# Reordering GpSimd's loop work and the first steps behind the loop in a fused attention and expert kernel

### What is the reference?

```python
# layer 1: 16 heads of 8 features, softmax over 257 keys
x = x + xattn(layernorm(x), ctx, ctx, wq, bq, wk, bk, wv, bv, wo, bo)

# layer 2, u = layernorm(x), per batch of 32 tokens
xf = concat([u[:, :1], u[:, 1:] @ WB.T])
xb = concat([u[:, 1:] @ WBf.T, u[:, -1:]])
gamma = sigmoid(xf @ w1.T + xb @ w2.T + b)
x = x + gamma * (xf + xb) + (1 - gamma) * u

# layer 3, per token of layernorm(x)
weights, selected = top_k(inputs @ gate_kernel, 2)
weights = softmax(weights)
# rows sorted by expert, then for each row with its expert e:
hidden = silu(row @ w0[e]) * (row @ w1[e])
out = sum over both choices of weight * (hidden @ wo[e])
x = x + out
```

### What does the change do?

It moves work within each engine's program. In GpSimd's loop the expert count and the edges of the mixing come ahead of the spreading factors, the residual goes to the second turn, the queries of a tile are masked in the second turn (those of the second tile in the fourth), and the root of the output statistics comes behind them. Behind the loop the values of the last batch are weighed ahead of the first slot tile's transposition; the seventh tile's turning and the sixth tile's ranks come ahead of the first slot tile's products, and the mixing of the seventh tile follows one step earlier. The seventh tile's turned features use bank 2 in place of bank 7.

```diff
--- before.py
+++ after.py
@@ -621,27 +621,29 @@
                     last_key(b + 2)
                 if b >= 1:
                     keep_last(b - 1)
-                if r == 0 and b >= BPT:
-                    spread_scales(b // BPT - 1)
-                    residual(b // BPT - 1)
-                if b == B - 2:
-                    residual(NT - 1)
                 if b == B - 1:
                     keep_last(b)
                     add_heads(b - 2)
+                    tile_root(0, NT - 2)
                     spread_scales(NT - 1)
                     continue
-                if at(b, WO_AT + 1) is not None:
-                    tile_root(0, at(b, WO_AT + 1))
                 if at(b, LOGITS_AT + 1) is not None:
                     count_experts(at(b, LOGITS_AT + 1))
                 if at(b, TURN_AT + 1) is not None:
                     edges(at(b, TURN_AT + 1))
+                if r == 0 and b >= BPT:
+                    spread_scales(b // BPT - 1)
                 if at(b, MIX_AT + 1) is not None:
                     mix_residual(at(b, MIX_AT + 1))
                     tile_root(1, at(b, MIX_AT + 1))
-                if r == 3 and b // BPT + 1 < NT:
+                if r == 1 and b >= BPT:
+                    residual(b // BPT - 1)
+                if b == B - 2:
+                    residual(NT - 1)
+                if (b == 3 or r == 1 and b > BPT) and b // BPT + 1 < NT:
                     queries(b // BPT + 1)
+                if at(b, WO_AT + 1) is not None:
+                    tile_root(0, at(b, WO_AT + 1))
                 if at(b, RANKS_AT + 2) is not None:
                     keep_slots(at(b, RANKS_AT + 2))
                     for c in range(TOPK):
@@ -658,18 +660,17 @@
                     mix_weights(4)
                     mix_weights(5)
             add_heads(B - 2)
+            count_experts(NT - 3)
             add_heads(B - 1)
-            tile_root(0, NT - 2)
-            count_experts(NT - 3)
+            edges(NT - 2)
             mix_residual(NT - 2)
-            edges(NT - 2)
             keep_slots(NT - 3)
-            store_rows(NT - 3, 0)
+            for c in range(TOPK):
+                store_rows(NT - 3, c)
             tile_root(0, NT - 1)
-            store_rows(NT - 3, 1)
+            tile_root(1, NT - 2)
             mix_residual(NT - 1)
             edges(NT - 1)
-            tile_root(1, NT - 2)
 
             last_row = pool.to_reg(TOPK * TOK - 1)
 
@@ -838,7 +839,9 @@
                     act.wait_ge(hid_ready, s - 1)
                 act.activation(silu_sb[s % 2][:], bank[s % 2][:], ACT.Silu).then_inc(silu_ready, 1)
 
+            normalise(NT - 2)
             slot_features(0)
+            unturned(NT - 2, bank[2][:, C_TURN])
             act.activation(table_loader[:], minus_half[:, 0:1], ACT.Silu)
             for s in range(SLOT_TILES):
                 gated(s)
@@ -847,8 +850,6 @@
                 if s + 1 < SLOT_TILES and s + 1 not in LATE_TURNS:
                     slot_features(s + 1)
                 if s == 0:
-                    normalise(NT - 2)
-                    unturned(NT - 2, bank[7][:, C_TURN])
                     row_weights(NT - 3)
                     take_mix(NT - 2, bank[7])
                 elif s == 1:
@@ -1083,10 +1084,7 @@
 
             def between_halves(s):
 
-                if s == 1:
-                    pe.wait_ge(u_ready, NT - 1)
-                    mix(NT - 2, bank[7])
-                elif s == 2:
+                if s == 2:
                     pe.wait_ge(row_ft_ready, NT - 1)
                     mix(NT - 1, bank[7])
                     pe.wait_ge(ranks_read, NT - 2)
@@ -1100,11 +1098,9 @@
             def behind_halves(s):
 
                 if s == 0:
-                    pe.wait_ge(logits_read, NT - 2)
-                    ranks(NT - 3, bank[6])
                     output_product(NT - 1, bank[3])
                     pe.wait_ge(o_masked_ready, B)
-                    turn_normed(NT - 2, bank[7])
+                    mix(NT - 2, bank[7])
                 elif s == 1:
                     pe.wait_ge(mixed_ready, NT - 1)
                     turn_normed(NT - 1, bank[7])
@@ -1136,6 +1132,8 @@
                 if m == 0:
                     pe.wait_ge(slot_ft_ready, s + 1)
                     pe.wait_ge(w01_in[s % W_BUFS], 16 * (s // W_BUFS + 1))
+                if s == 0 and m == 1:
+                    pe.wait_ge(u_ready, NT - 1)
                 if s == 1:
                     pe.wait_ge((spread_read, x1_ready)[m], NT)
                 if s >= 2:
@@ -1178,9 +1176,11 @@
                 expert[s] = pe.value_load(tile_expert[0:1, s:s + 1], min_val=0, max_val=E - 1)
 
             load_expert(0)
-            pe.wait_ge(pt0_ready, B)
+            weigh_values(B - 1)
             turn_slots(0)
-            weigh_values(B - 1)
+            turn_normed(NT - 2, bank[2])
+            pe.wait_ge(logits_read, NT - 2)
+            ranks(NT - 3, bank[6])
             spread(NT - 1, bank[1])
             for s in range(SLOT_TILES):
 
@@ -1485,6 +1485,7 @@
             take_output(B - 2)
             top_two(NT - 3, bank[6])
             take_output(B - 1)
+            take_slots(NT - 3, bank[6])
             plan(0, 2)
             scale_last(NT - 1, bank[1])
             scale_keys(NT - 1, bank[1])
@@ -1501,7 +1502,6 @@
             def behind_hidden(s):
 
                 if s == 0:
-                    take_slots(NT - 3, bank[6])
                     add_output(NT - 1, bank[3])
                     output_statistics(NT - 1)
                     plan(1, 0)
```

### What does the profiler show before the change?

How to read it: one execution, slowest core, us unless ns; L and a number is a source line. 1 busy time by engine, 2 the same in 40 slices (tenths; PEclk the granted TensorE clock), 3 DMA queues, 4 the chain that set the end, 5 groups by cost and what they waited for, 6 DMA issues and landing times.

```text
span 276.6 us, 6671 instructions
## 1 busy us (share of the span) xinstructions
PE 221.9 (80%) x2073; PEld 189.4 (68%) x2073; DVE 143.0 (52%) x475; ACT 145.9 (53%) x473; POOL 131.3 (47%) x336
## 2 busy tenths in 40 slices
PE   6889988867876895796687867467686999999991
PEld 6767766656754774584465655357586889999991
DVE  2688886665585374457558428628561112122312
ACT  2468886675585376468558528635432334444420
POOL 2765856442574463536456265527672222333311
PEclk9999999997999597779999779979996899999998
DMA  7699420400400360000000000521567356668524
GB/s 220 260 321 323 152 78 2 152 2 1 154 21 2 114 212 1 2 2 19 2 0 22 2 2 11 180 88 54 151 200 250 97 180 183 190 195 235 202 76 156
DMA packets 17473, 31.23 MB, mean 113 GB/s; under 512 B 2318, under 2 KB 9617, under 8 KB 17440
## 3 DMA queue, kind: packets, MB, share of 16 engines
q1 hardware_dynamic: 15824, 28.15, 32.4%
q0 software_dynamic: 1184, 2.13, 2.3%
q10 hardware_dynamic: 432, 0.54, 0.7%
HBM read 22.08 MB, written 9.05 MB: 113 GB/s over the span
## 4 chain that ended last, share of the span: by engine, by line
PE 47%; issue 20%; DVE 10%; POOL 9%; DMA 5%; ACT 2%; another core or an unknown queue 2%; SPq 2%; POOLq 1%; DVEq 0%; ACTq 0%
PE bank L1145 14%; PE bank L1157 6%; PE bank L947 5%; PE bank L902 4%; PE bank L937 4%; PE bank L977 4%; DVE neg_max L1281 3%; PE bank L904 3%; DMA slot_sb<-table 2%; POOL qbd_sb L531 2%; DMA table<-rows_tok,slot_at 2%; POOL tile_rstd L562 1%; DMA vec_sb<-vectors 1%; PE bank L1001 1%
## 5 line engine op out<-in xcount | busy, mean ns | idle before, releaser
L738 ACT ACTIVATE p_sb<-bank,neg_max 128x257 f32<-128x257 f32 x128 | 59.5, 473 | 59.5 <-DVE neg_max L1281 55.9
L1281 DVE TENSOR_REDUCE neg_max<-bank 128x1 f32<-128x257 f32 x128 | 49.1, 422 | 47.7 <-PE bank L937 15.8
L1145 PE MATMUL bank<-slot_ft,w_now 128*128 128x128 f32 x368 | 50.6, 287 | 2.9 <-ACT slot_ft L820 2.5
L1145 PEld LDWEIGHTS bank<-slot_ft,w_now 128*128 128x128 f32 x368 | 47.1, 201 | 5.0 <-ACT slot_ft L820 2.9
L1534 DVE TENSOR_TENSOR hid_ft<-silu_sb,bank 128x512 f32<-128x512 f32 x23 | 15.8, 687 | 46.9 <-PE bank L1145 28.5
L679 POOL DMA_INDIRECT planes<-y_sb,slot_sb x21 | 20.6, 980 | 40.3 <-ACT y_sb L829 39.3
L937 PE MATMUL bank<-kv_sb,qbd_sb 32*128 32x257 f32 x256 | 25.9, 433 | 16.5 <-POOL qbd_sb L531 15.3
L947 PE MATMUL bank<-ident,p_sb 128*128 128x128 f32 x256 | 36.6, 291 | 2.6 <-ACT pt_sb L747 2.6
L747 ACT ACTIVATE pt_sb<-bank 128x512 f32<-128x512 f32 x64 | 35.0, 610 | 0.3 <-PE bank L947 0.3
L947 PEld LDWEIGHTS bank<-ident,p_sb 128*128 128x128 f32 x256 | 32.4, 153 | 3.2 <-ACT p_sb L738 2.8
L937 PEld LDWEIGHTS bank<-kv_sb,qbd_sb 32*128 32x128 f32 x256 | 12.8, 186 | 24.6 <-issue 21.9
(11 more groups left out here) (183 smaller groups left out, 340.6 us busy)
## 6 DMA issues: line engine op xcount, KB each, us to landing
w_now<-w SPq DMA_DIRECT2D x23, 512.0 KB
table<-empty_rows SPq DMA_DIRECT2D x3, 1310.0 KB, 11.1
ctx_sb<-ctx_keys SPq DMA_DIRECT2D x7, 512.0 KB, 4.2
wo_sb<-wo SPq DMA_DIRECT2D x8, 256.0 KB, 4.0
slot_sb<-table SPq DMA_DIRECT2D x23, 65.5 KB, 4.2
planes<-zero_rows SPq DMA_DIRECT2D x2, 512.0 KB
pt_sb<-planes SPq DMA_DIRECT2D x2, 512.0 KB, 4.4
table<-empty_rows SPq DMA_DIRECT2D x1, 982.5 KB, 11.1
```

Source lines behind the costliest of these rows:

```text
L738: act.activation(p_sb[b % 2][:, g, :], s_bank[g][:, 0:SKV], ACT.Exp, bias=neg_max[b % 2][:, g:g + 1], accum_out=sum_last[:, 0, b, g:g + 1] ...
L1145: last = pe.matmul(bank[2 * m + s % 2][:, tile(c)], w01_now[s % W_BUFS][:, m, tile(c)], slot_ft[s % 2][:], start=True, stop=True)
L1281: dve.tensor_reduce(neg_max[b % 2][:, g:g + 1], s_bank[g][:, 0:SKV], AX.X, ALU.max, negate=True).then_inc(max_ready, 1)
```

### How fast was the old version?

| | us |
|---|---|
| median of 3 runs | 279.27 |
| lowest, highest | 277.16, 281.19 |
| the profiled execution's own time | 278.35 |
| its span | 276.6 |
| TensorE matmuls busy | 221.9 (80%) |
| ScalarE busy | 145.9 (53%) |
| VectorE busy | 143.0 (52%) |
| GpSimd busy | 131.3 (47%) |
| mean granted TensorE clock, share of full | 0.928 |

### What was predicted before the run?

No engine is full; the chain of scores, maxima, exponentials and transposes sets the turns, and GpSimd stops it twice per group. Gains 15 + 11 - 5 + 2 = 23 us gave 256 us, forecast 259 us with an unseen wait, range 251 to 269 us.

### Faster or slower?

New time over old: 0.881, so faster.

| | before | after |
|---|---|---|
| median, us | 281.93 (10 runs) | 246.88 (10 runs) |
| lowest, highest | 277.16, 289.98 | 244.11, 247.90 |
| span of the profiled execution | 276.6 | 244.3 |
| matmuls busy, us | 221.9 | 210.3 |

The changed kernel takes 0.881 of the time before (95% interval 0.875 to 0.887).

The account below looks back on a forecast made before the run.

Parts of the forecast that it names:

- The removed waits: Attention loop: TensorE's waits for masked queries and expert counts nearly vanish, giving 15 us over six tiles and 11 us over five.
- The counts' remainder of 0.3 us per group: Attention loop: what was expected to stay of TensorE's second wait once counts precede the spreading factors, 0.3 us.
- What comes back: Loop's second turn: residual and queries delay the head addition before VectorE's product, charged 0.9 us per six groups, 5 us.
- Behind the loop: After the loop: last values and the seventh tile's work fill a 3.6 us wait for the first slot, giving about 2 us.
- The allowance of 3 us: Whole kernel: a new wait not seen takes some of the gain, so 256 us becomes a forecast of 259 us.
- The way to slower: Loop: head addition costs its whole 1.5 us per group, removed waits return nothing; 288 us, chance of slower 0.03.

### Why was the prediction wrong in size?

The main cause of the measured 35.1 us: in the attention loop GpSimd no longer holds TensorE up twice in every group of four batches, once with the masked queries and once with the expert counts. Between the first and the seventh output product the kernel became 32.9 us shorter, by the two profiles: 22.0 us are idle time of TensorE that is gone, and 10.9 us come because the same 1058 matmuls ran at the full 2.4 GHz (granted clock 1.00, 0.90 before). With only GpSimd's order in the loop changed the kernel took 246.83 us, with the whole change 246.88 us. With the queries alone put back it took 263.45 us, with the spreading factors alone put back ahead of the counts 263.41 us.

- **The removed waits: right, a little low.** The forecast took 15 us for the queries and 11 us for the counts. In the traces TensorE's waits of 15.3 and 12.5 us for them went. The counts' remainder of 0.3 us per group did not appear; the counts were ready when TensorE came.
- **What comes back: right in place, low in size.** It was said that the head addition, now behind residual and queries, would hold up VectorE's product, at 5 us. TensorE's waits behind that product rose from 1.9 to 9.0 us, by 7.1 us. The net of all waits, 21 us by the forecast, was 22.0 us of idle time.
- **The clock: the term that was missing.** The sum counted every removed wait as its own length and left the matmuls behind it as they were, though the timeline of the kernel before showed eight score matmuls behind a gap of 3.04 us taking 1.44 us, and 0.72 us elsewhere. This step failed: 0 us stood for 10.9 us. That the gaps cause the slow stretches, and that these lie on the path, was shown by filling the gaps of the kernel before with idle products that end with the wait: the same stretch went from 134.7 to 126.1 us, with the saving in the groups whose clock had been low, and the time from 280.26 to 272.14 us. With the queries alone put back into the changed kernel it took 263.45 us, and with their gaps filled as well 255.86 us. The Trainium skill, TensorE: Matmul & The Clock Gate, section "What's actually happening", says that the array runs at half its clock after idleness and at its full clock once it is kept busy. The two fills agree: from the first to the seventh output product the granted clock rose from 0.90 to 1.00 in the kernel before, and from 0.93 to 1.00 with the queries put back.
- **Behind the loop: a gain of 2 us was forecast, and none is seen.** The kernel with the loop's order alone was as fast (246.83 us) as the one with the whole change (246.88 us). The first slot's wait did shrink, from 3.6 to 1.6 us, but the part behind the seventh output product took 106.0 us in the changed kernel's profile and 104.5 us in that of the kernel before. That difference proves no loss either: the old code of this part took 104.5, 104.7, 108.5 and 109.9 us in four profiles, the new code 106.0 to 106.4 us in four. In the changed kernel GpSimd idles 3.5 us, to 154.1 us, ahead of scattering the sixth tile's rows; by the code it waits there for the row weights, which ScalarE writes behind its first gate activation and ends at 153.3 us. No run singled out that wait, so its part stays open.
- **The allowance of 3 us** for a wait not seen had nothing to stand for, and the range was laid around a sum without the clock. The range ended at 251 us, 4.1 us above the measured time; moved down by the clock's 10.9 us it would have reached from 240 to 258 us, around it.
- **The way to slower** (removed waits lay bare another chain and return nothing, 288 us) did not come: VectorE's wait ahead of the maxima and ScalarE's ahead of the exponentials shrank with TensorE's (VectorE's from 47.7 to 13.1 us, ScalarE's from 55.9 to 24.2 us in the whole span).

### What carries over to other kernels?

When a wait of TensorE is to be removed, look at the duration of its matmuls behind the wait and compare it with the same lines elsewhere: what they take too long belongs to the price of the wait, here half as much again (10.9 us beside 22.0 us). On an engine that works in program order, put first what is ready and what another engine waits for, and last what waits for an input itself; then read whom the moved work now delays. A fill must be sized by its measured duration: here 12 products of 0.235 us fitted a gap of 3 us and the time fell by 6 to 8 us, while 20 products outlasted it and the kernel took 286.38 us beside 283.93 us without them.

### What did the runs show of the hardware beyond this?

The clock did not drop behind every gap. In the kernel before, gaps of 2.94 and 3.04 us were followed by slow matmuls, but behind a gap of 3.00 us at 129 us the next eight transposes of probabilities took 1.04 us, the time at full clock, and that whole group ran at a clock of 1.00:

```profile
132.02 0.92 PE L937 MATMUL bank<-kv_sb,qbd_sb 32*128 32x257 f32 x8 [3.00 <-POOL qbd_sb L531]
...
134.18 1.04 PE L947 MATMUL bank<-ident,p_sb 128*128 128x128 f32 x8
```

It took 21.5 us, its neighbours 24.7 and 24.5 us. Nor does the length of a gap alone decide: in the changed kernel with the queries put back, eight transposes took 1.91 us behind a gap of 2.05 us and 1.04 us behind one of 2.02 us. So the price of like gaps varies from group to group. Whether it also varies from run to run is not shown, since only profiled executions have a trace, but the mean clocks suggest it: in one set of seven runs of the kernel before, the fastest, 276.04 us, had a mean granted clock of 0.931 and the slowest, 286.98 us, one of 0.881. The ten runs of the changed kernel, with no such gaps in the loop, lie within 3.8 us, those of the kernel before within 12.8 us.
